# A stack of recurrent and attention layers on one core: the softmax's weights move from a PSUM bank into SBUF, and the LSTM's gate inputs get that bank for themselves

## The chip, the cores and the metric

The kernel runs on 1 core of a Trainium2 chip. The metric is the device time of one execution in microseconds (us), as the median of several runs. A core has TensorE (PE in the profile), VectorE (DVE), ScalarE (ACT), GpSimd (POOL) and SyncE (SP), which here only issues transfers. The on-chip memories are SBUF and PSUM. The kernel uses all eight PSUM banks, each of 128 partitions x 512 floats.

## The reference

A sequence of 64 steps, 64 samples and 256 features goes through four layers, and each layer's output is added to its input. All of it is float32.

```python
x = x + rnn(x, h0=cond, Wx0, Wh0, b0)              # h = tanh(h @ Wh + x_t @ Wx + b)
x = x + attention(x, cond, WQ, WK, WV, WO)          # 16 heads of 64
x = x + lstm(x, h0=cond, Wx2, Wh2, b2)              # gates i, f, o, g of 256 each
x = x + rnn(x, h0=cond, Wx3, Wh3, b3)

# attention, at each time l: one relay position from cond, and the keys at l-1, l, l+1
K = concat([ak, k[l-1], k[l], k[l+1]])
V = concat([av, k[l-1], k[l], k[l+1]])              # the keys serve as values too
alphas = softmax(q[l] . K / 8)                      # 4 weights for each head
att = sum_j alphas[j] * V[j]
out = att @ WO + bO
```

## The kernel before

The four layers run at the same time, as a pipeline over time steps. The program is written as 80 **slots** (`for slot in range(SLOTS)` on every engine). In slot s the first RNN does step s, and every later stage works on an earlier step, by a fixed offset: keys 2 slots later (`KEYS`), products of queries and keys 4 (`SCORES`), the weighted sum 6 (`MIX`), its transposition 7 (`TURN`), the output projection 10 (`OUT`), the input side of the LSTM's gates 12 (`GATE_X`), the LSTM step 14 (`LSTM`), the second RNN 16 (`RNN3`). The order on an engine is that in which its loop is written, and semaphores tie the engines together. So an instruction that waits holds up all that stands behind it on its engine.

A projection of two time steps (a pair, 128 rows) is made in two halves of 512 columns, one half in each of two slots. `exact` splits both operands into a high and a low part and makes three matmuls for each block of 128 features (lines 859 to 861), so a projection of keys, queries or gate inputs is six matmuls of 512 columns. The output projection comes in two of every four slots, those with slot mod 4 = 2 and 3, 24 matmuls of 256 columns in each, so PE has more work in these than in the others. Some slots are named below by their number: slots 41, 42, 43 and 44 are one turn of this pattern, and the trace shows it repeating every 41.5 us.

What the change touches:

- **The softmax's weights.** In a slot with an even step, `normalise` on VectorE sums the four exponentials (L657), inverts the sum (L660), writes the relay position's weight to SBUF (L663, `relay_weight`), and the weights of the three places into the PSUM bank `ps_w` (L665). `weigh`, in every slot, multiplies the three keys of 512 floats with them: L675, one instruction of 1,536 elements per partition, or two of 1,024 and 512 where the ring of keys wraps. In it one operand (the weights, each repeated 64 times) is read from PSUM and the other (`key`) from SBUF.
- **GpSimd beside it.** `weigh_relay` (L335) starts as soon as the relay's weight is there and runs in the same stretch as L675. `add_places` (L340, L342, L345) follows when L675 is done. `fold_relay` (L353), `add_rnn3` (L359), `less_condition` (L319) and the split of q (L324) are its other work. All of it reads and writes SBUF alone.
- **The gate inputs.** PE projects keys (`project_keys`) and gate inputs (`project_gates`) into one bank, `ps_k`. In each slot: keys are projected, ScalarE copies them out (`keep_keys`, L473), ScalarE writes the gates' bias into the bank (`seed_gate_x`, L425), PE adds the projection to it (L859 to L861), and ScalarE copies the result to SBUF (`keep_gate_x`, L434). Then the bank is free for the next slot's keys.
- **The LSTM's loop.** ScalarE writes the gate inputs into `ps_lstm` (L411), PE adds the recurrent product (L838), ScalarE takes the tanh (L454), VectorE makes the cell (L624, L626, L630), ScalarE its tanh (L458), VectorE the output (L635), PE transposes it (L845), and ScalarE keeps it (L463), which the next step's L838 needs.
- **The split of the gates' input.** In even slots VectorE makes `x_lo` (`split_x2`, L652), which that slot's projection of gate inputs needs. In VectorE's order it stands behind the cell and ahead of `normalise` and `weigh`.

Of the kernel before, what the change touches and what calls it, by code (L numbers as in the profile page):

```python
# [5 lines left out]
N, T, D = 64, 64, 256  # L6
HEADS, HEAD_DIM = 16, 64
E = HEADS * HEAD_DIM
P = 128
# [6 lines left out]
J = 3  # L16
# [21 lines left out]
def sequence_stack_kernel(nc, x_in, cond_in, cond2_in, gate_bias_in, rnn_bias_in, rnn_half_bias_in, q_bias_in, k_bias_in, v_bias_in, out_bias_in,  # L38
# [5 lines left out]
    with ctx:  # L44
# [40 lines left out]
        score = sb("score", [2, J + 1, HH])  # L85
        weight = sb("weight", [2, J + 1, HH])
        top = sb("top", [2, HH])
        total = sb("total", [2, HH])
# [38 lines left out]
        ps_q, ps_k, ps_lstm, ps_rnn = bank("ps_q"), bank("ps_k"), bank("ps_lstm"), bank("ps_rnn")  # L127
        ps_hid, ps_att, ps_o, ps_w = bank("ps_hid"), bank("ps_att"), bank("ps_o"), bank("ps_w")

# [249 lines left out]
        def _(act):  # L379
# [38 lines left out]
            def seed_gate_x(v):  # L418

                if v == 0:  # L420
                    act.wait_ge(ld_gate_bias, 16)
                    act.wait_ge(gate_bias_doubled, 1)
                wait(act, keys_done, min(v + GATE_X - KEYS + 1, T))
                wait(act, gate_x_kept, v)
                nc.scalar.activation(ps_k[:], gate_bias[:, v % 2], ACT.Copy).then_inc(gate_x_seeded, 1)  # L425

            def keep_gate_x(v):
                i, g = divmod(v, 2)
                if v == 0:
                    act.wait_ge(wo_lo_done, KT)  # L430
                act.wait_ge(gate_x_mm, v + 1)
                wait(act, gate_seeded, 2 * i - 1 + g)
                for s in range(2):
                    last = nc.scalar.activation(gate_x[g * N:(g + 1) * N, (2 * i + s) % 3], ps_k[s * N:(s + 1) * N],  # L434
                                                ACT.Copy)
                last.then_inc(gate_x_kept, 1)
# [95 lines left out]
            for slot in range(SLOTS):  # L532
# [34 lines left out]
                if u is not None:  # L567
                    keep_keys(u)
                v = step_of(slot, GATE_X)
                if v is not None and u is not None:  # L570
                    seed_gate_x(v)
                i = pair_ended(slot)
# [3 lines left out]
                if u is not None:  # L576
                    split_att(u)
                if v is not None:
                    keep_gate_x(v)
# [5 lines left out]
                v = step_of(slot + 1, GATE_X)  # L585
                if v is not None and step_of(slot + 1, KEYS) is None:
                    seed_gate_x(v)
# [15 lines left out]
        def _(dve):  # L603
# [10 lines left out]
            def set_relay_values():  # L614
                dve.wait_ge(nk_done, 1)
                dve.wait_ge(ld_v_bias, 16)
                nc.vector.tensor_tensor(relay_dd[:], relay_dd[:], relay_nk[:], ALU.add).then_inc(ad_done, 1)
                dve.wait_ge(ad_done, 1)
                dve.wait_ge(av_mm, 1)
                nc.vector.tensor_tensor(relay_dd[:], ps_w[:], relay_dd[:], ALU.add).then_inc(ad_done, 1)  # L620

# [33 lines left out]
            def normalise(i):  # L655
                dve.wait_ge(exp_done, i + 1)
                nc.vector.tensor_reduce(total[:], weight[:].rearrange("p s j h -> p s h j"), AX.X,  # L657
                                        ALU.add).then_inc(totalled, 1)
                dve.wait_ge(totalled, i + 1)
                nc.vector.reciprocal(scale[:], total[:]).then_inc(inverted, 1)  # L660
                dve.wait_ge(inverted, i + 1)
                wait(dve, relay_mixed, 2 * i)
                nc.vector.tensor_tensor(relay_weight[:], weight[:, :, J], scale[:], ALU.mult).then_inc(weighed, 1)  # L663
                alpha = ps_w[:, 0:2 * J * HH].rearrange("p (s j h) -> p s j h", s=2, j=J)
                nc.vector.tensor_tensor(alpha, weight[:, :, 0:J], scale[:].unsqueeze(2).broadcast_to([P, 2, J, HH]),  # L665
                                        ALU.mult).then_inc(weighed, 1)

            def weigh(u):
                i, h = divmod(u, 2)
                dve.wait_ge(weighed, 2 * i + 2)  # L670
                wait(dve, att_done, u)
                alpha = ps_w[:, h * J * HH:(h + 1) * J * HH]
                for j, n, a in places(i):
                    w = alpha[:, j * HH:(j + n) * HH]
                    last = nc.vector.tensor_tensor(by_head(mix[:, j:j + n]),  # L675
                                                   w.unsqueeze(2).broadcast_to([P, n * HH, HEAD_DIM]),
                                                   by_head(key[:, h, a:a + n]), ALU.mult)
# [112 lines left out]
        def _(pe):  # L790
# [72 lines left out]
            def project_keys(u):  # L863
# [5 lines left out]
                wait(pe, keys_done, u)  # L869
                wait(pe, gate_x_kept, min(u + KEYS - GATE_X, T))  # L870
                for k in range(KT):
# [4 lines left out]
            def project_gates(v):  # L876
# [5 lines left out]
                for k in range(KT):  # L882
                    last = exact(ps_k[:], (x2_hi[:, k], x2_lo[:, k]), (wx_hi[:, k, g], wx_lo[:, k, g]),
                                 start=False, stop=(k == KT - 1))
# [63 lines left out]
            for slot in range(SLOTS):  # L948
# [17 lines left out]
                if slot == 3:  # L966
                    pe.wait_ge(ld_wv, 16)
                    project_condition(ps_w, stage_v, av_mm)
                if slot == 4:
# [72 lines left out]
```

## Time and profile before

| | |
|---|---|
| median of 3 runs | 744.02 us (743.98 to 744.42) |
| profiled execution | 744.87 us, of which the span from first to last instruction is 743.1 us |
| mean granted TensorE clock | 0.987 of full speed |
| busy share: PE, DVE, ACT, POOL | 93%, 79%, 60%, 57% |

The share of an engine is an average over the whole span. The time belongs to stretches with different limits: the start with loads and short slots, the slots from 16 to 63 in which every layer is at work, and the end, in which only the later layers are.

### The profile page before, as it was taken

What the parts mean: (1) busy time and instruction counts of PE and PEld (TensorE: products, weight loads), DVE (VectorE), ACT (ScalarE), POOL (GpSimd) and SP (SyncE); (2) the same over time, 40 slices, a digit from 0 to 9 for tenths busy, and PEclk for the clock granted to TensorE, in tenths of its full rate; (3) what the DMA queues carried; (4) which work ended last, traced back from release to release, by engine and by line L of the source; (5) the groups of instructions that cost most, each with busy time, mean ns of one, the idle gap of its engine ahead of it and who ended that gap; (6) DMA issues with size and microseconds to landing.
All of it is one profiled execution on the core that took longest, in us unless ns stands there. A gap on an engine that the chain in (4) does not pass through costs nothing.

```text
span 743.1 us, 12936 instructions
## 1 busy us (share of the span) xinstructions
PE 688.1 (93%) x4217; PEld 471.5 (63%) x4217; DVE 587.9 (79%) x966; ACT 446.5 (60%) x1026; POOL 420.1 (57%) x452
## 2 busy tenths in 40 slices
PE   5867989999999999999999999999999999897985
PEld 2555757676666767676766767676766667564543
DVE  2679998988889897988888897988888897886221
ACT  3634365756666675757666665757566665655562
POOL 1138766755666565666566565765566675556001
PEclk9999999999999999999999999999999999999996
DMA  8932111111111121211111120212111111200000
GB/s 289 304 98 68 29 36 23 29 30 40 35 42 44 22 57 22 57 30 50 30 37 44 36 51 16 57 30 57 23 36 44 43 29 22 51 15 2 14 15 15
DMA packets 22114, 36.62 MB, mean 49 GB/s; under 512 B 3616, under 2 KB 11424, under 8 KB 21408
## 3 DMA queue, kind: packets, MB, share of 16 engines
q1 hardware_dynamic: 22048, 35.80, 18.0%
q8 instruction: 35, 0.57, 0.3%
q14 instruction: 31, 0.25, 0.1%
HBM read 13.76 MB, written 4.19 MB: 24 GB/s over the span
## 4 chain that ended last, share of the span: by engine, by line
PE 69%; DVE 11%; ACT 9%; issue 7%; DMA 3%; POOL 1%; SPq 0%; DVEq 0%; ACTq 0%; POOLq 0%
PE ps_lstm L838 14%; PE ps_k L859 7%; PE ps_k L861 6%; PE ps_k L860 6%; PE ps_rnn L809 4%; PE ps_rnn L816 4%; PE ps_o L859 4%; PE ps_o L860 4%; PE ps_o L861 4%; PE ps_att L901 3%; ACT gate_x L434 3%; PE ps_q L860 3%; PE ps_q L859 3%; PE ps_q L861 3%; DVE weighing L696 3%
## 5 line engine op out<-in xcount | busy, mean ns | idle before, releaser
L335 POOL TENSOR_TENSOR att<-relay_weight,relay_d 128x512 f32<-128x512 f32 x64 | 68.2, 1066 | 117.1 <-DVE relay_weight L663 109.9
L838 PE MATMUL ps_lstm<-lstm_wh,h 128*64 128x512 f32 x512 | 123.4, 603 | 10.0 <-ACT h L463 7.9
L696 DVE TENSOR_TENSOR weighing<-ps_q,key 128x1536 f32<-128x1536 f32 (+1 forms) x84 | 113.4, 1370 | 6.6 <-issue 2.8
L340 POOL TENSOR_TENSOR weighing<-weighing 128x512 f32<-128x512 f32 x64 | 86.0, 1343 | 56.2 <-DVE weighing L675 56.1
L675 DVE TENSOR_TENSOR weighing<-ps_w,key 128x1536 f32<-128x1536 f32 (+1 forms) x84 | 113.4, 1369 | 1.1
L703 DVE TENSOR_REDUCE score<-weighing 128x24 f32<-128x1536 f32 x64 | 112.2, 1753 | 2.2
L434 ACT ACTIVATE gate_x<-ps_k 64x512 f32<-64x512 f32 x128 | 75.9, 593 | 53.0 <-PE ps_k L861 52.1
L345 POOL TENSOR_TENSOR att<-weighing 128x512 f32<-128x512 f32 x64 | 82.1, 1282 | 9.5 <-POOL weighing L342 0.4
L342 POOL TENSOR_TENSOR weighing<-weighing,att 128x512 f32<-128x512 f32 x64 | 82.2, 1284 | 0.0
L385 ACT ACTIVATE rows<-ps_rnn 128x256 f32<-128x256 f32 (+1 forms) x80 | 27.2, 340 | 88.8 <-PE ps_rnn L816 88.6
L809 PE MATMUL ps_rnn<-rnn_w,X 128*64 128x256 f32 (+1 forms) x640 | 76.0, 361 | 0.4 <-ACT ps_rnn L397 0.4
L624 DVE SCALAR_TENSOR_TENSOR gates<-gates,cell 128x128 f32<-128x128 f32 x64 | 20.3, 318 | 68.4 <-ACT gates L454 68.4
L838 PEld LDWEIGHTS ps_lstm<-lstm_wh,h 128*64 128x64 f32 x512 | 34.1, 138 | 63.7 <-issue 38.4
L859 PE MATMUL ps_o<-att_hi,wo_hi 128*128 128x256 f32 x256 | 74.2, 290 | 0.0
L816 PE MATMUL ps_rnn<-rnn_w,hid 128*64 128x256 f32 (+1 forms) x640 | 71.7, 347 | 0.0
L319 POOL TENSOR_TENSOR xd<-X,cond 128x256 f32<-128x256 f32 x32 | 24.9, 778 | 82.7 <-DVE X L641 82.7
L860 PE MATMUL ps_o<-att_lo,wo_hi 128*128 128x256 f32 x256 | 71.5, 279 | 0.0
L861 PE MATMUL ps_o<-att_hi,wo_lo 128*128 128x256 f32 x256 | 71.3, 279 | 0.0
L859 PE MATMUL ps_k<-wx_hi,x_hi 128*128 128x512 f32 x128 | 56.4, 440 | 4.9 <-ACT ps_k L425 2.9
L359 POOL TENSOR_TENSOR X<-X,hid 128x128 f32<-128x128 f32 x64 | 31.7, 496 | 50.8 <-ACT hid L445 50.8
L859 PE MATMUL ps_q<-wq_hi,q_hi 128*128 128x512 f32 x128 | 51.4, 401 | 7.5 <-ACT ps_q L404 7.5
L859 PE MATMUL ps_k<-wk_hi,xd_hi 128*128 128x512 f32 x128 | 55.5, 434 | 0.0
(103 smaller groups left out, 1612.7 us busy)
## 6 DMA issues: line engine op xcount, KB each, us to landing
key<-key SPq DMA_DIRECT2D x128, 128.0 KB, 2.2
out<-X SPq DMA_DIRECT2D x16, 256.0 KB, 2.5
X<-x_in SPq DMA_DIRECT2D x10, 256.0 KB, 3.1
rnn_w<-rnn_in SPq DMA_DIRECT2D x2, 512.0 KB, 4.1
key<-wk_in SPq DMA_DIRECT2D x1, 1024.0 KB, 7.6
weighing<-wq_in SPq DMA_DIRECT2D x1, 1024.0 KB, 10.6
lstm_wh<-wv_in SPq DMA_DIRECT2D x1, 1024.0 KB, 12.2
X<-x_in SPq DMA_DIRECT2D x1, 1024.0 KB, 13.4
```

The source lines that it names most:

```text
L340: nc.gpsimd.tensor_tensor(mix[:, 0], mix[:, 0], mix[:, 1], ALU.add).then_inc(mix_pair, 1)
L342: nc.gpsimd.tensor_tensor(mix[:, 2], mix[:, 2], att[:, u % 2], ALU.add).then_inc(mix_pair2, 1)
L434: last = nc.scalar.activation(gate_x[g * N:(g + 1) * N, (2 * i + s) % 3], ps_k[s * N:(s + 1) * N], ACT.Copy)
L675: last = nc.vector.tensor_tensor(by_head(mix[:, j:j + n]), w.unsqueeze(2).broadcast_to([P, n * HH, HEAD_DIM]), by_head(key[:, h, a:a + n]) ...
L696: last = nc.vector.tensor_tensor(prod[:, j:j + n], ps_q[:].unsqueeze(1).broadcast_to([P, n, HALF]), key[:, h, a:a + n], ALU.mult)
L703: nc.vector.tensor_reduce(score[:, u % 2, 0:J].rearrange("p j h -> p (j h)"), by_head(prod[:]), AX.X, ALU.add).then_inc(summed, 1)
L809: nc.tensor.matmul(ps_rnn[r, cols], X[:, k, columns(t)], rnn_w[layer][:, 0, k, w], start=False, stop=False, skip_group_check=True)
L816: last = nc.tensor.matmul(ps_rnn[r, cols], hid[:, (slot + 1) % 2, k, layer * N:(layer + 1) * N], rnn_w[layer][:, 1, k, w], start=False, st ...
L838: last = nc.tensor.matmul(ps_lstm[half * N:(half + 1) * N], h2[:, k], lstm_wh[:, k, half], start=False, stop=(k == KT - 1), skip_group_che ...
L859: nc.tensor.matmul(dst, s_hi, m_hi, start=start, stop=False, skip_group_check=True)
L860: nc.tensor.matmul(dst, s_hi, m_lo, start=False, stop=False, skip_group_check=True)
L861: return nc.tensor.matmul(dst, s_lo, m_hi, start=False, stop=stop, skip_group_check=True)
```

## The change

The weights get a tensor of their own in SBUF, `alpha` (2 x 3 x 8 floats per partition). VectorE writes it there and reads it from there. The bank that they leave is renamed `ps_x`. The gates' bias, projection and copy-out use it in place of `ps_k`. Two waits go with the shared bank: ScalarE's before the bias is written (`keys_done`), and PE's before keys are projected (`gate_x_kept`). The bias is now always written at the end of the slot before, behind `keep_h2`, where until now it stood only in the slots after the last keys. The relay's value projection, which used the bank once in slot 3, uses it still.

```diff
@@ the tensors
+        alpha = sb("alpha", [2, J, HH])
-        ps_hid, ps_att, ps_o, ps_w = bank("ps_hid"), bank("ps_att"), bank("ps_o"), bank("ps_w")
+        ps_hid, ps_att, ps_o, ps_x = bank("ps_hid"), bank("ps_att"), bank("ps_o"), bank("ps_x")
@@ ScalarE: seed_gate_x and keep_gate_x
-                wait(act, keys_done, min(v + GATE_X - KEYS + 1, T))
                 wait(act, gate_x_kept, v)
-                nc.scalar.activation(ps_k[:], gate_bias[:, v % 2], ACT.Copy).then_inc(gate_x_seeded, 1)
+                nc.scalar.activation(ps_x[:], gate_bias[:, v % 2], ACT.Copy).then_inc(gate_x_seeded, 1)
...
-                    last = nc.scalar.activation(gate_x[g * N:(g + 1) * N, (2 * i + s) % 3], ps_k[s * N:(s + 1) * N],
+                    last = nc.scalar.activation(gate_x[g * N:(g + 1) * N, (2 * i + s) % 3], ps_x[s * N:(s + 1) * N],
                                                 ACT.Copy)
@@ ScalarE: the slot
                     keep_keys(u)
-                v = step_of(slot, GATE_X)
-                if v is not None and u is not None:
-                    seed_gate_x(v)
...
                 if t is not None:
                     keep_h2(t)
                 v = step_of(slot + 1, GATE_X)
-                if v is not None and step_of(slot + 1, KEYS) is None:
+                if v is not None:
                     seed_gate_x(v)
@@ VectorE: normalise and weigh
-                alpha = ps_w[:, 0:2 * J * HH].rearrange("p (s j h) -> p s j h", s=2, j=J)
-                nc.vector.tensor_tensor(alpha, weight[:, :, 0:J], scale[:].unsqueeze(2).broadcast_to([P, 2, J, HH]),
+                nc.vector.tensor_tensor(alpha[:], weight[:, :, 0:J], scale[:].unsqueeze(2).broadcast_to([P, 2, J, HH]),
                                         ALU.mult).then_inc(weighed, 1)
...
-                alpha = ps_w[:, h * J * HH:(h + 1) * J * HH]
                 for j, n, a in places(i):
-                    w = alpha[:, j * HH:(j + n) * HH]
+                    w = alpha[:, h, j:j + n].rearrange("p j h -> p (j h)")
@@ PE: project_keys and project_gates
-                wait(pe, gate_x_kept, min(u + KEYS - GATE_X, T))
...
-                    last = exact(ps_k[:], (x2_hi[:, k], x2_lo[:, k]), (wx_hi[:, k, g], wx_lo[:, k, g]),
+                    last = exact(ps_x[:], (x2_hi[:, k], x2_lo[:, k]), (wx_hi[:, k, g], wx_lo[:, k, g]),
                                  start=False, stop=(k == KT - 1))
```

On ScalarE, these are the instructions from the copy-out of the keys (`key<-ps_k`) of an odd slot in the middle of the program to the first RNN's tanh (`rows<-ps_rnn`) of the next slot, before the change:

```order
L473 ACTIVATE key<-ps_k 128x512
L425 ACTIVATE ps_k<-gate_bias 128x512
L483 ACTIVATE xd_hi<-xd 128x256
L490 ACTIVATE att_hi<-ps_att 128x512
L434 ACTIVATE gate_x<-ps_k 64x512 x2
L411 ACTIVATE ps_lstm<-gate_x 128x512
L463 ACTIVATE h<-ps_hid 128x128
L478 ACTIVATE q_hi<-X 128x256
L385 ACTIVATE rows<-ps_rnn 128x256
```

And these are the same place with the change:

```order
L473 ACTIVATE key<-ps_k 128x512
L483 ACTIVATE xd_hi<-xd 128x256
L490 ACTIVATE att_hi<-ps_att 128x512
L434 ACTIVATE gate_x<-ps_x 64x512 x2
L412 ACTIVATE ps_lstm<-gate_x 128x512
L463 ACTIVATE h<-ps_hid 128x128
L425 ACTIVATE ps_x<-gate_bias 128x512
L478 ACTIVATE q_hi<-X 128x256
L386 ACTIVATE rows<-ps_rnn 128x256
```

The write of the bias (`<-gate_bias`) has moved from behind the keys to behind `keep_h2` (`h<-ps_hid`), ahead of the next slot's tanh, and it writes for the next slot's projection.

On VectorE, this is an even slot before the change, from the split of the gates' input (`x_lo`) to the sum of the products (`score`):

```order
L652 TENSOR_TENSOR x_lo<-X,x_hi 128x256
L657 TENSOR_REDUCE total<-weight 128x16
L660 RECIPROCAL scale<-total 128x16
L663 TENSOR_TENSOR relay_weight<-weight,scale 128x16
L665 TENSOR_TENSOR ps_w<-weight,scale 128x48
L675 TENSOR_TENSOR weighing<-ps_w,key 128x1536
L696 TENSOR_TENSOR weighing<-ps_q,key 128x1536
L703 TENSOR_REDUCE score<-weighing 128x24
```

And the same with the change:

```order
L650 TENSOR_TENSOR x_lo<-X,x_hi 128x256
L655 TENSOR_REDUCE total<-weight 128x16
L658 RECIPROCAL scale<-total 128x16
L661 TENSOR_TENSOR relay_weight<-weight,scale 128x16
L662 TENSOR_TENSOR alpha<-weight,scale 128x48
L671 TENSOR_TENSOR weighing<-alpha,key 128x1536
L692 TENSOR_TENSOR weighing<-ps_q,key 128x1536
L699 TENSOR_REDUCE score<-weighing 128x24
```

Nothing has moved on VectorE. The multiplication in `weigh` now has both of its inputs in SBUF, where one of them was in PSUM. The order on PE and on GpSimd is the same before and after.

## Rows read from the trace of the kernel before

**Rows 1.** The page: busy time of each engine, then the chain by engine.

```profile
PE 688.1 (93%) x4217; PEld 471.5 (63%) x4217; DVE 587.9 (79%) x966; ACT 446.5 (60%) x1026; POOL 420.1 (57%) x452
...
PE 69%; DVE 11%; ACT 9%; issue 7%; DMA 3%; POOL 1%; SPq 0%; DVEq 0%; ACTq 0%; POOLq 0%
```

**Rows 2.** Busy time by stretch: slots 6 to 13, then 16 to 63.

```profile
49.00:105.00 56.00, 44.00 (x295) 33.86 (x295) 53.98 (x68) 26.02 (x66) 45.39 (x44) 0.97 0.20 48
127.47:625.15 497.68, 492.75 (x2930) 337.94 (x2928) 429.69 (x716) 321.45 (x720) 312.72 (x336) 1.00 0.15 38
```

**Rows 3.** Timeline of DVE, slots 41 to 45: start, duration, instruction [idle before].

```profile
387.99 0.29 DVE L624 SCALAR_TENSOR_TENSOR gates<-gates,cell 128x128 f32<-128x128 f32 x1 [0.19 <-ACT gates L454]
...
390.24 1.81 DVE L675 TENSOR_TENSOR weighing<-ps_w,key 128x1024 f32<-128x1024 f32 x2
...
397.20 0.65 DVE L732 TENSOR_TENSOR X<-X,h 128x128 f32<-128x128 f32 x1
...
399.24 0.42 DVE L652 TENSOR_TENSOR x_lo<-X,x_hi 128x256 fp32r<-128x256 f32 x1
...
400.26 0.21 DVE L665 TENSOR_TENSOR ps_w<-weight,scale 128x48 f32<-128x48 f32 x1
400.51 1.76 DVE L675 TENSOR_TENSOR weighing<-ps_w,key 128x1536 f32<-128x1536 f32 x1
...
409.09 0.29 DVE L624 SCALAR_TENSOR_TENSOR gates<-gates,cell 128x128 f32<-128x128 f32 x1 [2.22 <-ACT gates L454]
...
420.57 0.29 DVE L624 SCALAR_TENSOR_TENSOR gates<-gates,cell 128x128 f32<-128x128 f32 x1 [1.33 <-ACT gates L454]
...
423.31 1.76 DVE L675 TENSOR_TENSOR weighing<-ps_w,key 128x1536 f32<-128x1536 f32 x1
...
429.58 0.55 DVE L624 SCALAR_TENSOR_TENSOR gates<-gates,cell 128x128 f32<-128x128 f32 x1
```

**Rows 4.** Timeline of POOL in slots 41 and 42.

```profile
389.43 0.74 POOL L319 TENSOR_TENSOR xd<-X,cond 128x256 f32<-128x256 f32 x1 [0.83 <-DVE X L641]
390.12 1.10 POOL L335 TENSOR_TENSOR att<-relay_weight,relay_d 128x512 f32<-128x512 f32 x1
...
396.96 0.74 POOL L324 TENSOR_TENSOR q_lo<-X,q_hi 128x256 fp32r<-128x256 f32 x1
400.43 1.05 POOL L335 TENSOR_TENSOR att<-relay_weight,relay_d 128x512 f32<-128x512 f32 x1 [2.72 <-DVE relay_weight L663]
```

**Rows 5.** Timeline of PE: the first gate input matmul of slot 42.

```profile
400.27 0.47 PE L859 MATMUL ps_k<-wx_hi,x_hi 128*128 128x512 f32 x1
```

**Rows 6.** Timeline of DVE and POOL at two other places.

```profile
15.67 1.22 DVE L606 TENSOR_TENSOR wk_lo<-key,wk_hi 128x1024 fp32r<-128x1024 f32 x1
15.90 1.57 POOL L319 TENSOR_TENSOR xd<-X,cond 128x256 f32<-128x256 f32 x1 [15.46 <-DVE X L641]
...
637.38 1.09 POOL L335 TENSOR_TENSOR att<-relay_weight,relay_d 128x512 f32<-128x512 f32 x1
637.49 1.13 DVE L626 SCALAR_TENSOR_TENSOR gates<-gates 128x128 f32<-128x128 f32 x1
```

**Rows 7.** Groups by line and shape: busy us, mean ns | idle before.

```profile
L620 DVE TENSOR_TENSOR relay_dd<-ps_w,relay_dd 128x512 f32<-128x512 f32 x1 | 0.7, 692 | 2.2 <-PE ps_w L852 2.2
L617 DVE TENSOR_TENSOR relay_dd<-relay_dd,relay_nk 128x512 f32<-128x512 f32 x1 | 0.7, 684 | 0.0
```

**Rows 8.** Waits between 49 and 105 us: total, times, longest.

```profile
ACT ps_q L404 <- DVE weighing L696: 6.8, 3, 3.3
```

**Rows 9.** Timeline of ACT in slots 41 and 42.

```profile
387.36 0.60 ACT L454 ACTIVATE gates<-ps_lstm 128x512 f32<-128x512 f32 x1 [0.70 <-PE ps_lstm L838]
...
390.01 0.60 ACT L425 ACTIVATE ps_k<-gate_bias 128x512 f32<-128x512 f32 x1
...
396.71 0.26 ACT L450 ACTIVATE weight<-weight 128x64 f32<-128x64 f32 x1 [0.64 <-DVE weight L711]
```

**Rows 10.** Who waited for the bias writes of line 425: total us, times.

```profile
  PE ps_k L859: 2.9, 5
```

More of the change, by code:

```diff
@@ L577, in _ @@
                     split_att(u)
+                v = step_of(slot, GATE_X)
                 if v is not None:
@@ L619, in set_relay_values @@
                 dve.wait_ge(av_mm, 1)
-                nc.vector.tensor_tensor(relay_dd[:], ps_w[:], relay_dd[:], ALU.add).then_inc(ad_done, 1)
+                nc.vector.tensor_tensor(relay_dd[:], ps_x[:], relay_dd[:], ALU.add).then_inc(ad_done, 1)
             def lstm_cell(t):
@@ L967, in _ @@
                     pe.wait_ge(ld_wv, 16)
-                    project_condition(ps_w, stage_v, av_mm)
+                    project_condition(ps_x, stage_v, av_mm)
                 if slot == 4:
```

## The prediction

> **What bounds the kernel now.** I read the page's busy times and its chain first. PE is busy 93% of the span and holds 69% of the chain that ended last; VectorE has 79% and 11% [rows 1]. Then the busy times by stretch, which say where that average comes from. Between 49 and 105 us VectorE is busy for 53.98 of 56.0 us, and PE for 44.00: VectorE bounds this stretch. The waits say the same: ScalarE waits up to 3.3 us for line 696 before it can write the query bias, which PE's queries need [rows 8]. In the 48 slots from 16 to 63 it is the other way: PE is busy 492.75 of 497.68 us, VectorE 429.69 [rows 2]. Four slots take 497.68 / 12 = 41.5 us. VectorE's 68 idle us there look ample, so the third view is the timeline of one turn, slots 41 to 45, to see where they lie. They lie in two slots: line 624 waits 2.22 us for the gates in slot 43 and 1.33 us in slot 44, but 0.19 in slot 41, and in slots 42 and 45 not at all [rows 3]. So VectorE is at its limit from slot 44 through 41 to 42, and has room only in 42 to 44. What PE needs from it there is `x_lo`: line 652 ends at 399.24 + 0.42 = 399.66 in slot 42, and PE begins the projection at 400.27 [rows 3, 5]. That is 0.61 us apart. Line 675 waits for line 665 on its own engine and starts 0.04 after its end [rows 3]; between engines I allow 0.09, an estimate, which leaves 0.52 of slack.
>
> **The move of the bias write.** Line 425 takes 0.60 us on ScalarE [rows 9], and moves from behind the keys to behind `keep_h2`. What it costs there: the tanh of the first RNN, the two seeds behind it and the LSTM's gates come up to 0.60 us later, if ScalarE has no slack. It has: it waits 0.70 us for PE before the gates of slot 41, and 0.64 us before the exponentials of slot 42 [rows 9]. So 0.60 is just hidden; if that cover went, it would be 0.60 a slot at most. What it gives: PE waited for this write 5 times in all, 2.9 us together [rows 10]. The bank's other wait, PE's before the keys, shows nowhere. Part of the 2.9 lies in the first stretch, where VectorE is the bound, so I take 1 us gained, with bounds of 0 and 2.9. If VectorE gets late the move also spares the write from standing behind the late cell, and without this the loss below would be larger.
>
> **The weights in SBUF, alone.** The instruction itself should cost the same. Line 617 has both inputs in SBUF and takes 684 ns for 512 elements; line 620 has one in PSUM and takes 692 [rows 7]. 8 ns in each of 64 slots, in two pieces in some, are under 1 us of VectorE's time, most of it where VectorE has room. I take 0. The Trainium skill, "VectorE: DVE Perf Modes", section on the TRN2 errata, has a table with a fixed part of 58 cycles for SBUF to SBUF and 120 for PSUM to SBUF at 0.96 GHz; by it, an estimate, each would get 65 ns shorter and VectorE would save 4.2 us over 64 slots. The rows above show an eighth of that, and I go by them.
>
> **The weights in SBUF, beside GpSimd.** This is the term that decides. Near 637 us GpSimd's line 335 runs from 637.38 to 638.47. VectorE's line 626, whose inputs are both in SBUF and which has 128 elements, starts at 637.49 and takes 1.13 us: it ends 0.15 us after line 335. Line 624, of the same shape, takes 0.29 undisturbed [rows 3]. So it did nothing until line 335 was through. It goes the other way too: line 606 (two SBUF inputs) starts at 15.67 and takes 1.22, and line 319, started at 15.90, takes 1.57 in place of 0.74 [rows 4, 6]. Line 732 in slot 42 ends 0.15 us after line 324 in the same way [rows 3, 4]. But line 675, with its weights in PSUM, lies beside line 335 without harm: in slot 42 from 400.51 for 1.76 us, with line 335 from 400.43 to 401.48; in slot 41 from 390.24 for 1.81, with line 335 from 390.12 to 391.22 [rows 3, 4]. With `alpha` in SBUF line 675 becomes the kind that is stopped. Whether a repeated operand and 1,536 elements are stopped like 128 plain ones these rows don't show; I take it that they are. The Trainium skill, "SBUF — State Buffer", section "Who interferes with whom", says that a Vector instruction with two SBUF inputs contends with a GpSimd instruction that reads SBUF, that the second to start is blocked for the whole of the first, and that one with a single SBUF input isn't touched. By that rule the term is the one that I work out here; the rows so far agree with it.
>
> The price for one: line 335 has started first, by 0.08 us in slot 42 and 0.12 in slot 41. A stopped instruction of 128 elements ends 0.15 us after the release, about 1.1 ns an element, so 1,536 elements end 1.61 to 1.68 us after it. Slot 42: 401.48 + 1.61 = 403.09 against 402.27 before, 0.82 later. Slot 41: 391.22 + 1.68 = 392.90 against 392.05, 0.85 later. I take 0.85.
>
> **The sum, slots 16 to 63.** Slot 44: line 675 ends 0.85 late, GpSimd's additions start as much later, and all that follows on VectorE shifts with them. Line 624 of slot 45 had no idle time before it [rows 3], so slot 45 (the next turn's 41) begins 0.85 late; the 0.19 of idle is eaten by GpSimd's line 359, which shifts too. Slot 41 adds 0.85. The exponentials of slot 42 wait for VectorE, and its gates stand behind them, but these shift no more than VectorE itself. So line 652 of slot 42 ends 1.70 late, at 401.36, and PE begins at 401.45 and not 400.27: **1.18 us lost each turn**. Then slot 42's own 0.85 comes on top (2.55), against PE's 1.18: VectorE is 1.37 behind, and the 2.22 of idle ahead of slot 43 holds it. In slot 43 another 0.85 fits into the 1.33 ahead of slot 44. The loss comes once in each turn, at slots 18 to 62: 12 x 1.18 = 14.2 us.
>
> **Slots 6 to 13.** Eight instructions of line 675 (or their pairs) lie where VectorE has 2.0 us idle in all [rows 2]. Low: 8 x 0.85 - 2.0 = 4.8. High: in the odd slots there line 675 can get in ahead of line 319 (0.74 us [rows 4]), and then the split of xd, which needs 319, and line 335 behind it are some 1.6 late in place of 0.85: 4 x 0.85 + 4 x 1.6 = 9.8. I take 7.5.
>
> **The end.** Slots 64 to 69 have six more of them. In the odd ones line 335 already runs ahead, as at 637.38 [rows 6], and costs nothing new. Three of 0.85, less idle time ahead of the gates: 2, with bounds of 0 and 3.
>
> Sum: 14.2 + 7.5 + 2 - 1 = 22.7 us. The profiled execution was 744.87 us with a span of 743.1; the median is 744.02, 0.85 less, and I add the sum to the median: **767 us**, 3.1% slower.
>
> **The rivals.**
> - *The room takes most of it.* VectorE's idle share is 14% in the long stretch [rows 2]. If a stopped instruction costs less than 0.85, say 0.45 as its start overlaps the wait, each turn loses 2 x 0.45 - 0.52 = 0.4, so 12 x 0.4 + 8 x 0.45 = 8 us: 752. For it: nothing in the rows; against it: the 1.13 of line 626. 0.09.
> - *No room at all.* VectorE late in every slot, as new collisions with lines 353, 359 and 324 come on top. All 64 steps at 0.85 are 54 us, 798 us; half of the room lost, about 782. Against it: 48 x 0.85 = 41 us is less than the 68 of idle. 0.06.
> - *No contention.* A repeated operand is read once and held, so that the instruction is never stopped; it decides if the instruction still lies whole beside line 335. Then only the bias write counts: 744.0 - 1 = 743.0 us, within the 0.2% (1.5 us) that a measurement of this kernel can tell from no change. For it: none of the stopped instructions in the rows repeats an operand. Against it: the other input, `key`, is a plain one and comes from SBUF too. 0.05.
> - *Faster.* Nothing contends and PE gets all 2.9 us of its waits for the bias write back [rows 10]: 744.0 - 2.9 = 741.1 us. It is decided by whether those waits end last, which they do where PE has no other idle time, in the long stretch. Against it: they are 5 in 64, and the first stretch is VectorE's. 0.04. The fixed part of the skill's page "VectorE: DVE Perf Modes", named above, would take up to 4.2 us more.
>
> **How the numbers follow.** The forecast as worked out has 0.76. Its own range comes from 12 x (1.18 with 0.82 and 0.9 for 0.85, so 1.1 to 1.3) = 13 to 16, from 4.8 to 9.8, from 0 to 3 and from -2.9 to 0: 759 to 773, and wider for collisions that I can't place, 755 to 777. To leave no more than 2 in 10 out, I reach to 752 and 778. Slower by over 0.2% are the forecast and the first two rivals, 0.91; within it is *no contention*, 0.05; faster is 0.04.
>
> **What the changed profile would show.** Line 671 (which was 675) with a mean of about 2.6 us for 1,536 elements in place of 1.75, starting at the same distance from line 335 as before; its share of VectorE up by some 50 us. PE waiting for `x_lo` (line 650) once in each turn, a bit over 1 us, in slots with number mod 4 = 2, and a turn of 42.7 us in place of 41.5. No wait of PE for the bias write in the long stretch. The first stretch, slots 6 to 13, some 7 us longer. If line 671 keeps 1.75 us, the mechanism is wrong. If it takes 2.6 and PE doesn't wait for `x_lo`, the slack was misread.

## The result and the profile after

The changed kernel takes 767.52 us as the median of 4 runs (764.7 to 768.87), the kernel before 744.0 beside it. The ratio is 1.031, with an interval of 1.028 to 1.034. The profiled execution took 768.87 us with a span of 767.1. In short: the multiplication by the weights now has both inputs in SBUF and stands still while GpSimd's relay weighing runs. Below this is called the **stop**. VectorE gets late by it, and PE loses the time at one wait in each turn of four slots. Profile rows come from single executions, so small differences between them need not be those of the medians.

The page of the changed kernel, busy times and chain. PE has kept its work and lost share; VectorE is now on a third of the chain, where it was on a ninth [rows 1].

```profile
PE 691.7 (90%) x4217; PEld 471.6 (61%) x4217; DVE 644.0 (84%) x966; ACT 439.7 (57%) x1026; POOL 428.7 (56%) x452
...
PE 38%; DVE 35%; issue 12%; ACT 6%; POOL 4%; DMA 3%; SPq 0%; DVEq 0%; POOLq 0%; ACTq 0%
```

Where the time went is told by stretches. First the kernel before, cut at the first RNN's tanh of slots 6, 16 and 64 (columns: stretch, its us, then busy us of PE, its weight loads, DVE, ACT and POOL):

```profile
43.13:127.47 84.34, 70.61 (x467) 53.63 (x469) 78.54 (x107) 41.12 (x103) 60.12 (x59) 0.98 0.16 38
...
625.15:743.10 117.95, 94.89 (x614) 60.09 (x610) 61.28 (x121) 63.36 (x160) 41.43 (x48) 0.93 0.07 19
```

Then the changed kernel, cut at the same places:

```profile
44.16:134.89 90.73, 72.84 (x467) 54.46 (x469) 83.63 (x105) 41.52 (x103) 66.61 (x58) 0.96 0.16 36
134.89:646.64 511.75, 492.90 (x2930) 337.77 (x2928) 472.47 (x715) 314.72 (x720) 313.43 (x335) 1.00 0.15 37
646.64:767.10 120.46, 95.03 (x614) 58.37 (x610) 68.84 (x123) 62.73 (x159) 42.73 (x51) 0.94 0.07 18
```

Slots 16 to 63 took 497.68 us [rows 2] and take 511.75: 14.07 more, 1.17 a turn of four slots, with the same PE work (492.75 and 492.90) and 42.8 us more on VectorE. Slots 6 to 15 take 6.4 us more, the end 2.5. The missing 1.0 of the 24.0 us between the spans lies ahead of slot 6, where the changed kernel's profile shows a granted clock of 0.96 and the other's 1.00. The 6.4 us are a loss of 7.3 in slots 6 to 13 and a gain of 0.9 in slots 14 and 15 (21.55 us against 22.44, both at a granted clock of 1.00). Slots 6 to 13, before and after:

```profile
43.13:105.03 61.90, 48.48 (x323) 37.02 (x325) 58.64 (x74) 28.29 (x72) 45.42 (x44) 0.97 0.18 44
```

```profile
44.16:113.34 69.18, 51.29 (x325) 38.01 (x327) 63.21 (x74) 28.74 (x74) 52.95 (x45) 0.95 0.17 39
```

The multiplication, by shape (busy us, mean ns). It took 1,752 ns for 1,536 elements; the write of the weights, 210 ns into PSUM, takes 201 into SBUF.

```profile
L671 DVE TENSOR_TENSOR weighing<-alpha,key 128x1536 f32<-128x1536 f32 x44 | 109.9, 2497 | 2.0 <-POOL att L346 1.2
L671 DVE TENSOR_TENSOR weighing<-alpha,key 128x1024 f32<-128x1024 f32 x20 | 39.7, 1985 | 0.3
```

VectorE's timeline in slots 41 to 45, the rows that answer to [rows 3]:

```profile
405.50 2.66 DVE L671 TENSOR_TENSOR weighing<-alpha,key 128x1024 f32<-128x1024 f32 x2
...
415.39 0.42 DVE L650 TENSOR_TENSOR x_lo<-X,x_hi 128x256 fp32r<-128x256 f32 x1
...
416.62 2.58 DVE L671 TENSOR_TENSOR weighing<-alpha,key 128x1536 f32<-128x1536 f32 x1
424.77 0.29 DVE L622 SCALAR_TENSOR_TENSOR gates<-gates,cell 128x128 f32<-128x128 f32 x1 [1.31 <-ACT gates L454]
...
436.29 0.29 DVE L622 SCALAR_TENSOR_TENSOR gates<-gates,cell 128x128 f32<-128x128 f32 x1 [1.08 <-ACT gates L454]
...
446.11 0.55 DVE L622 SCALAR_TENSOR_TENSOR gates<-gates,cell 128x128 f32<-128x128 f32 x1
```

GpSimd's and PE's rows beside them:

```profile
405.39 1.09 POOL L336 TENSOR_TENSOR att<-relay_weight,relay_d 128x512 f32<-128x512 f32 x1
...
416.55 1.04 POOL L336 TENSOR_TENSOR att<-relay_weight,relay_d 128x512 f32<-128x512 f32 x1 [2.70 <-DVE relay_weight L661]
...
415.86 0.49 PE L855 MATMUL ps_x<-wx_hi,x_hi 128*128 128x512 f32 x1 [1.31 <-DVE x_lo L650]
```

These rows show the whole mechanism. Line 336 starts 0.07 us ahead of line 671, as before, and takes its usual 1.04; line 671 ends at 419.20, 1.61 after line 336's end at 417.59. PE stands still for 1.31 us until `x_lo` is there, and only in slot 42: in slots 43 and 44 VectorE still waits for the gates, 1.31 and 1.08 us. The chain of waits through slot 42 goes over VectorE from the products of slot 41 to `x_lo` and only then to PE (start, us, what):

```profile
410.20 1.77 DVE score L699
...
413.42 0.59 DVE X L728
...
414.51 0.30 DVE cell L628
414.83 0.32 ACT gates L458
...
415.39 0.43 DVE x_lo L650
415.81 0.04 issue
415.86 0.49 PE ps_x L855
```

And the wait by its total, in slots 16 to 63: once in each of the 12 turns (total us, times, longest us).

```profile
PE ps_x L855 <- DVE x_lo L650: 15.0, 12, 1.3
```

### The profile page after: what moved, and what is told of

Its sections match the earlier page's. It is cut to its first block, busy times and chain, and to the rows that moved or that the text cites. A ratio compares the mean times of both kernels' runs of the same rounds, so it can differ in the third digit from the quotient of the medians.

```text
span 767.1 us, 12873 instructions
## 1 busy us (share of the span) xinstructions
PE 691.7 (90%) x4217; PEld 471.6 (61%) x4217; DVE 644.0 (84%) x966; ACT 439.7 (57%) x1026; POOL 428.7 (56%) x452
## 4 chain that ended last, share of the span: by engine, by line
PE 38%; DVE 35%; issue 12%; ACT 6%; POOL 4%; DMA 3%; SPq 0%; DVEq 0%; POOLq 0%; ACTq 0%
PE ps_lstm L834 8%; DVE weighing L692 7%; DVE weighing L671 7%; DVE score L699 4%; PE ps_rnn L805 4%; PE ps_o L855 3%; PE ps_o L856 3%; PE ps_o L857 3%; PE ps_rnn L812 3%; DVE att_lo L715 3%; DVE cell L628 2%; DVE gates L622 2%; PE ps_x L855 2%; DMA key<-key 2%; ACT gates L458 2%
## 5 line engine op out<-in xcount | busy, mean ns | idle before, releaser
L671 DVE TENSOR_TENSOR weighing<-alpha,key 128x1536 f32<-128x1536 f32 (+1 forms) x84 | 162.2, 1949 | 2.3 <-POOL att L346 1.2
L834 PE MATMUL ps_lstm<-lstm_wh,h 128*64 128x512 f32 x512 | 123.9, 605 | 10.8 <-ACT h L463 7.5
L336 POOL TENSOR_TENSOR att<-relay_weight,relay_d 128x512 f32<-128x512 f32 x64 | 73.4, 1146 | 106.6 <-DVE relay_weight L661 99.3
L434 ACT ACTIVATE gate_x<-ps_x 64x512 f32<-64x512 f32 x128 | 75.8, 592 | 48.6 <-PE ps_x L857 47.6
L855 PE MATMUL ps_x<-wx_hi,x_hi 128*128 128x512 f32 x128 | 56.5, 441 | 17.3 <-DVE x_lo L650 16.1
L320 POOL TENSOR_TENSOR xd<-X,cond 128x256 f32<-128x256 f32 x32 | 28.9, 903 | 65.0 <-DVE X L639 65.0
L458 ACT ACTIVATE gates<-cell 128x128 f32<-128x128 f32 x64 | 19.9, 310 | 62.3 <-DVE cell L628 62.3
```

What stands on the lines that cost most here:

```text
L671: last = nc.vector.tensor_tensor(by_head(mix[:, j:j + n]), w.unsqueeze(2).broadcast_to([P, n * HH, HEAD_DIM]), by_head(key[:, h, a:a + n]) ...
L834: last = nc.tensor.matmul(ps_lstm[half * N:(half + 1) * N], h2[:, k], lstm_wh[:, k, half], start=False, stop=(k == KT - 1), skip_group_che ...
L855: nc.tensor.matmul(dst, s_hi, m_hi, start=start, stop=False, skip_group_check=True)
```

## The experiments

### Each part alone

**The weights in SBUF alone**, on the kernel before: the gate inputs stay in the keys' bank and the bias write behind the keys.

```diff
+        alpha = sb("alpha", [2, J, HH])
...
-                alpha = ps_w[:, 0:2 * J * HH].rearrange("p (s j h) -> p s j h", s=2, j=J)
...
-                    w = alpha[:, j * HH:(j + n) * HH]
+                    w = alpha[:, h, j:j + n].rearrange("p j h -> p (j h)")
```

> The kernel before, with the softmax's weights in SBUF and nothing else changed: the gate inputs still share the keys' bank, and the bias is written behind the keys. Theory (line 671 and GpSimd's line 336 stop one another): the whole loss is there, and the bias write stands behind the late cell in slots 4k+2, where it ends about 1.63 us late in place of 1.18, so 767.5 + 12 x 0.45 = 773 us, at least 767. Rival (the moved bias write costs the time on ScalarE): no loss, 744 us. Rival (half and half): about 756.

773.92 us, ratio 1.042 (1.038 to 1.045). The whole loss is in this part, and some 6 us more. In the long stretch PE waits for the bias write, which stands behind the late cell:

```profile
PE ps_k L858 <- ACT ps_k L426: 18.5, 24, 1.0
```

**The bank without the moved write**: the changed kernel, with the bias written behind the keys.

```diff
                     keep_keys(u)
+                v = step_of(slot, GATE_X)
+                if v is not None and u is not None:
+                    seed_gate_x(v)
...
-                if v is not None:
+                if v is not None and step_of(slot + 1, KEYS) is None:
                     seed_gate_x(v)
```

> The changed kernel, own bank for the gate inputs, weights in SBUF, but the bias is written behind the keys as before the change. Theory: with VectorE late, the bias write behind the late cell is the later of the two things that PE waits for; 773 us as for the weights alone in SBUF, so that moving the write is worth some 5 us and the bank by itself nothing. Rival (the moved write costs ScalarE time ahead of the tanh): below 767, towards 744.

773.99 us, 1.042 (1.039 to 1.045): the bank alone is worth nothing, and moving the write is worth 773.99 - 767.52 = 6.5 us once VectorE is late.

### How much GpSimd's work beside the multiplication matters

**Half of the relay's weighing**: line 336 does 256 of the 512 elements, and the rest of the relay's contribution is left out.

```diff
-                w = relay_weight[:, h].unsqueeze(2).broadcast_to([P, HH, HEAD_DIM])
+                w = relay_weight[:, h, 0:HH // 2].unsqueeze(2).broadcast_to([P, HH // 2, HEAD_DIM])
...
```

> The changed kernel, with the relay position weighed for only half of each row (256 of 512 elements on GpSimd's line 336; the other half of its contribution is left out). Theory: the stop follows the length of line 336. It falls from 1.05 to about 0.6 us, the multiplication of 1,536 elements from 2.50 to about 2.1 us, and the loss of a turn from 2 x 0.85 less the slack of about 0.5 to 2 x 0.4 less the same slack, so more than in half: 752 us, between 748 and 757. Rival (a fixed price of the SBUF operand): multiplication 2.5 us and 765 us or more.

754.19 us, 1.014 (1.012 to 1.016). The multiplication of 1,536 elements takes 2,121 ns and line 336 takes 691:

```profile
L671 DVE TENSOR_TENSOR weighing<-alpha,key 128x1536 f32<-128x1536 f32 x44 | 93.3, 2121 | 0.8
...
L336 POOL TENSOR_TENSOR att<-relay_weight,relay_d 128x256 f32<-128x256 f32 x64 | 44.2, 691 | 112.2 <-DVE relay_weight L661 104.6 <-DVE alpha L662 7.6
```

The excess over 1,752 ns falls from 745 to 369 ns, by 50%; the loss falls from 23.5 to 10.8 us, by 54%, and PE's wait for `x_lo` in the long stretch from 15.0 to 4.6 us. The loss is taken against the kernel before without this cut; the smaller cut of the next pair shows that the cut can gain some time by itself.

**One head of eight**, 64 of 512 elements, in the changed kernel, and **the same cut in the kernel before**. The rest of the relay's contribution is left out in both. (All these cut kernels set `att` to zero once, ahead of the first slot.) This cut takes `relay_weight[:, h, 0:1]` where the run above takes `0:HH // 2`.

> The changed kernel, with the relay position weighed for one head of eight (64 of 512 elements; the rest of its contribution is left out), so that GpSimd has almost nothing beside the multiplication. Theory: the multiplication takes 1.75 to 1.85 us, PE does not wait for x_lo, and the time is that of the kernel before with the same cut, within 3 us. Rival (some part of the loss has another cause in the change): more than 5 us above it.

> The kernel before with the same cut (64 of 512 elements of the relay's weighing, the rest left out). Control for the run of the changed kernel with this cut. With the weights in PSUM the weighing lay beside the multiplication without harm, so little is to be had: 740 to 744 us, the gain from small VectorE instructions that it stopped at the start and the end.

743.55 us (ratio to the kernel before 0.9998, 0.998 to 1.001) and 741.01 us (0.997, 0.996 to 0.9985). With GpSimd's relay weighing nearly gone, 21 of the 23.5 us are gone. The multiplication takes 1,845 ns. But 2.5 us stay between the two medians. The stretches show a loss and a gain in it: slots 6 to 15 take 88.76 us against 82.03, 6.7 more, and the long stretch 3.7 less. The two profiled spans differ by 5.0 us, so 2.0 more lie ahead of slot 6 and behind slot 63. And 0.9 of the 6.7 lie in slots 14 and 15, where PE is busy throughout and the granted clock is 0.93 in the changed kernel's profile and 1.00 in the other's. Slots 6 to 13 differ by 5.8. The long stretch:

```profile
133.01:627.07 494.06, 490.19 (x2930) 337.67 (x2928) 434.45 (x715) 317.66 (x721) 277.50 (x334) 1.00 0.16 38
```

```profile
125.38:623.16 497.78, 492.91 (x2930) 338.09 (x2928) 428.58 (x715) 321.34 (x720) 276.21 (x334) 1.00 0.15 38
```

The first row is the changed kernel's, the second the other's. In the early slots there is also the stop in the other direction. In the changed kernel with the cut, line 671 is first and GpSimd's `xd` (line 320, alone 0.73 us) has to wait for it (rows of both engines):

```profile
54.24 1.76 DVE L671 TENSOR_TENSOR weighing<-alpha,key 128x1536 f32<-128x1536 f32 x1
57.06 1.28 DVE L644 TENSOR_TENSOR xd_lo<-xd,xd_hi 128x256 fp32r<-128x256 f32 x1 [1.06 <-ACT xd_hi L483]
...
54.37 2.22 POOL L320 TENSOR_TENSOR xd<-X,cond 128x256 f32<-128x256 f32 x1 [0.23 <-DVE X L639]
56.55 0.29 POOL L336 TENSOR_TENSOR att<-relay_weight,relay_d 128x64 f32<-128x64 f32 x1
```

Line 320 ends at 56.59, 0.6 after line 671; ScalarE splits it; VectorE has stood idle for 1.06 us, and its line 644 is then stopped in turn by GpSimd's first addition.

The gain in the long stretch is the bias write's. In slot 42 of the kernel before, the write ends at 400.12, and the first gate input matmul starts at 400.27 [rows 5], 0.73 us after the start of the transposition ahead of it. `x_lo` was there at 399.66.

```profile
399.54 0.60 PE L901 MATMUL ps_att<-identity,att 128*128 128x128 f32 x4
...
399.52 0.60 ACT L425 ACTIVATE ps_k<-gate_bias 128x512 f32<-128x512 f32 x1
```

In the changed kernel with one head the matmul starts 0.43 us after the transposition's start:

```profile
403.28 0.60 PE L897 MATMUL ps_att<-identity,att 128*128 128x128 f32 x4
403.71 0.49 PE L856 MATMUL ps_x<-wx_hi,x_hi 128*128 128x512 f32 x1
```

So PE stood still for 0.30 us on the bias write in this turn. The other turns are alike: in the kernel before, the matmul starts 0.14 or 0.15 us after the write's end in all twelve. 12 x 0.30 = 3.6 us, the 3.7 that the long stretch gains. The rows of waits listed only 0.2 us of it, in one turn; the rest went under "issue".

### Does the order on GpSimd get around it?

**The relay's weighing behind the first addition**, in the changed kernel and in the kernel before. There it lies beside the products of queries and keys, which have one input in PSUM.

```diff
             def add_places(u):
                 pool.wait_ge(mix_done, u + 1)
                 nc.gpsimd.tensor_tensor(mix[:, 0], mix[:, 0], mix[:, 1], ALU.add).then_inc(mix_pair, 1)
+                weigh_relay(u)
...
-                    weigh_relay(u)
                     add_places(u)
```

> The changed kernel, with GpSimd's relay weighing (line 336) behind its first addition, where it lies beside the products of queries and keys, which have one input in PSUM. Theory (the stop by line 336): the multiplication of 1,536 elements falls back from 2.50 us on average to 1.75, PE's waits for x_lo go, and most of the 23.5 us come back; GpSimd's additions end 1.05 us later, which can stop small VectorE instructions at the slot's turn, so 750 us, between 744 and 757. Rival (an input in SBUF makes the multiplication slower by itself): it keeps about 2.5 us, and the time stays at 765 or above.

> The kernel before, weights in PSUM, with GpSimd's relay weighing behind its first addition, as in the run where that order was tried with the weights in SBUF (774.2 us). Theory (that order costs by itself, since GpSimd's additions end 1 us later and stop VectorE's small instructions at the turn of the slot; the SBUF weights cost nothing there): about the same loss with the weights in PSUM, 770 to 780 us, with the subtraction ahead of the exponentials at 0.9 us on average in place of 0.37. Rival (the SBUF weights still cost in that order): 744 to 755 us.

774.16 us (1.042, 1.039 to 1.045) and 774.5 us (1.042, 1.040 to 1.043). The first is a miss of the time: I had forecast 750, and at most 757. The multiplication did go back, to a mean of 1,790 ns, 37 more than in the second run. That difference is not the input's place: in slots 18 to 62 every one takes 1.74 to 1.76 us in both runs, and five others in the first run are still stopped (1.97 to 2.30). But GpSimd's additions end 1 us later and now stop VectorE's small instructions with two SBUF inputs at the end of the slot. The changed kernel in this order:

```profile
L671 DVE TENSOR_TENSOR weighing<-alpha,key 128x1536 f32<-128x1536 f32 x44 | 78.8, 1790 | 2.1 <-POOL att L347 1.4
...
L728 DVE TENSOR_TENSOR X<-X,h 128x128 f32<-128x128 f32 x64 | 46.7, 729 | 14.4 <-ACT h L463 14.4
...
L707 DVE TENSOR_TENSOR weight<-score,top 128x64 f32<-128x64 f32 x32 | 29.5, 921 | 1.1
```

The subtraction ahead of the exponentials takes 0.92 us and not 0.48, the last addition of the LSTM 0.73 and not 0.48. One of the subtractions starts behind GpSimd's last addition, which ends at 415.31, and ends with it:

```profile
414.02 1.29 POOL L347 TENSOR_TENSOR att<-weighing 128x512 f32<-128x512 f32 x1
414.24 1.15 DVE L707 TENSOR_TENSOR weight<-score,top 128x64 f32<-128x64 f32 x1
```

PE waits for `x_lo` again in each turn of the long stretch, 18.8 us in all. The second run, with the weights in PSUM, has the same small stops (0.97 us for the subtraction in place of 0.37, 0.77 for the addition in place of 0.48) and loses 31 us. So the order costs that much by itself, and with it the place of the weights makes no difference to the time.

### Where VectorE's lateness reaches PE

**`x_lo` ahead of the LSTM's gates and cell** in slots 42, 46, and so on, in the changed kernel and in the kernel before. ScalarE and VectorE both get the two conditions.

```diff
-                if pair_begins and slot >= T:
+                if pair_begins and (slot >= T or slot % 4 == 2):
                     split_x2(v // 2)
...
-                if pair_begins and slot < T:
+                if pair_begins and slot < T and slot % 4 != 2:
                     split_x2(v // 2)
```

> The changed kernel, with both halves of the split of the gates' input ahead of the LSTM's gates and cell in slots 4k+2 (42, 46, ...). The stop of line 671 stays. Theory (PE loses its time at the wait for x_lo, once in each turn, and the rest of VectorE's lateness finds room in slots 4k+3 and 4k): the 12 waits of 1.25 us go, 767.5 - 12 x 1.05 = 755 us, multiplication still at 2.5 us. Rival (VectorE bounds the long stretch as a whole): the waits move to another place and the time stays within 2 us of 767.5.

> The kernel before with x_lo ahead of the LSTM's gates and cell in slots 4k+2. Control for the run of the changed kernel with this order. PE didn't wait for x_lo there, so the theory expects no change, 744 us within 1.5. Rival (the order gains by itself, whatever the weights): 740 or less.

753.8 us (1.015, 1.010 to 1.019), against 767.5, with the stop as large as ever:

```profile
136.42:632.92 496.50, 492.15 (x2930) 336.71 (x2928) 475.24 (x715) 313.70 (x721) 312.74 (x335) 1.00 0.16 38
...
L671 DVE TENSOR_TENSOR weighing<-alpha,key 128x1536 f32<-128x1536 f32 x44 | 110.1, 2503 | 2.0 <-POOL att L346 1.2
```

VectorE is busy 475 us in the long stretch, as many as in the changed kernel, and yet the stretch takes 496.5, 1.2 less than before the change. The last run below has this order too and took 497.88 us there, so that 1.2 isn't a gain to count on. Either way, all of its 14 us were lost at that one wait. The control took 747.08 us (1.006, 1.003 to 1.008), where I had forecast no change, within 1.5: by itself the order costs 3.4 us, since it delays the cell by `x_lo`'s 0.42 and the bias write behind the cell with it. PE's wait for that write there:

```profile
PE ps_k L859 <- ACT ps_k L425: 5.0, 12, 0.5
```

With the write moved this price is not paid.

### The first stretch

**The products ahead of the multiplication in slots below 14**, in the changed kernel with `x_lo` ahead, and in the kernel before.

```diff
+                if slot < LSTM and u is not None:
+                    products(u)
                 if w is not None:
                     weigh(w)
...
-                    products(u)
+                    if slot >= LSTM:
+                        products(u)
```

> The changed kernel with x_lo ahead of the cell (753.8 us as it was run), and besides with the products of queries and keys (line 692, one input in PSUM) ahead of the multiplication (line 671) in the slots below 14, so that GpSimd's xd (line 320) and relay weighing (line 336) lie beside the products. The steady slots are left. Theory (between slots 6 and 16 the multiplication stops xd, which takes 2.2 us in place of 0.73, and VectorE then waits for its split; this and the stop by line 336 are the 8.6 us that this stretch still loses): xd back at 0.73, the stretch shorter by 3 to 8 us, 748 us in all, 745 to 752; GpSimd's additions come later and may stop other small ones, which is why not all of it. Rival (the stretch is longer for another cause, such as the bias write's place): 753 us or more.

> The kernel before with the same order in the slots below 14. Control: with the weights in PSUM nothing was stopped there by the multiplication, so only the cost of GpSimd's later additions is left: 744 to 749 us.

Both missed: 760.33 us (1.024, 1.019 to 1.028), 6.5 slower than without it, and 754.64 us (1.015, 1.012 to 1.018). The multiplication comes later, GpSimd's additions with it, and PE's transposition waits for them. Waits in slots 6 to 15 of the first of the two:

```profile
PE ps_att L898 <- POOL att L346: 10.3, 4, 3.3
```

In the kernel before with this order it is 11.5 us. This order moves the trouble and tells nothing of the 8.6 us that slots 6 to 15 still lose with `x_lo` ahead (92.91 against 84.34), so I took the stop away there in another way.

**The first three pairs' weights in PSUM.** The bank `ps_x` is idle until slot 12, so the changed kernel with `x_lo` ahead can keep the weights of slots 6 to 11 in it. The first bias write waits for the multiplication of slot 11.

```diff
+        def alphas(i):
+            if i < 3:
+                return ps_x[:, 0:2 * J * HH].rearrange("p (s j h) -> p s j h", s=2, j=J)
+            return alpha[:]
...
                     act.wait_ge(gate_bias_doubled, 1)
+                    act.wait_ge(mix_done, 6)
```

> The changed kernel with x_lo ahead of the cell (753.8 us), and the weights of the first three pairs (slots 6 to 11) in the bank ps_x, which the gate inputs do not need before the end of slot 11; all later weights in SBUF. Theory (the 8.6 us that the stretch from slot 6 to 16 lost there come from the multiplication and GpSimd stopping one another): six of the eight multiplications in it are free again, so about 6 us come back, 748 us, between 745 and 750, and the rest is the last two and the end. If it comes below 743.7 it beats both kernels, since the steady slots were already 1 us shorter. Rival (the bank or the moved bias write costs in that stretch): 752 us or more.

748.64 us (1.0076, 1.006 to 1.009). Slots 6 to 15 take 86.01 us against 92.91 without it and 84.34 in the kernel before: 6.9 of 8.6 us come back. Not all of that is the stop: 1.6 of the 6.9 lie in slots 14 and 15, where PE is busy throughout and the granted clock is 1.00 in this profile and 0.94 in that of the run without it. In slots 6 to 13 5.3 of 8.0 us come back, at 0.97 against 0.90, and the medians differ by 5.2. The cleanest comparison is with the kernel before, in slots 6 to 11, at the same granted clock. With the weights of these slots in PSUM the two take the same time, so nothing else in the change costs time there:

```profile
43.13:89.26 46.13, 35.93 (x243) 27.52 (x243) 43.76 (x55) 17.92 (x49) 33.97 (x33) 0.96 0.19 47
```

```profile
42.56:88.77 46.21, 35.92 (x243) 27.55 (x243) 43.81 (x55) 18.42 (x50) 33.95 (x33) 0.96 0.20 47
...
42.56:128.57 86.01, 70.78 (x467) 53.45 (x469) 80.07 (x104) 41.34 (x104) 60.48 (x58) 0.98 0.17 38
```

The first row is the kernel before's, the others this run's. Slots 12 and 13, whose weights are in SBUF, take 18.45 us here and 15.77 in the kernel before.

No version that does the whole computation beats the kernel before. The weights for all slots in PSUM beside a bank for the gate inputs weren't tried. All eight banks are taken, and if the free columns of another one could hold them stays open.

## Why the prediction was right, step by step

- **The price of one stop: right.** 0.82 to 0.85 us by my working; slot 42's multiplication takes 2.58 for 1.76, 0.82 more, and ends 1.61 after line 336, as worked out. The 1.61 itself doesn't follow from the 1.1 ns an element that stands beside it, which gives 1.69. The multiplications of the kernel before do give it: 1,218 ns for 1,024 elements and 1,752 for 1,536 are 1.04 ns an element, and 1,536 of them 1.60 us. That a repeated operand and 1,536 elements are stopped like 128 plain ones was an assumption, and the half and one-head runs show it.
- **The sum of the long stretch: right**, 14.2 us forecast and 14.07 measured, at the place named, slots 18 to 62. The run with `x_lo` ahead shows that no other wait carried it, as the loss there is gone with that wait.
- **The slack of 0.52 us between `x_lo` and PE: wrong in its reading.** PE didn't start at 400.27 because that was its time, but because the bias write had ended at 400.12. Without that it could have begun 0.30 earlier, so `x_lo` had some 0.2 us of slack. In the one-head run, where the write is long done, PE starts 0.05 to 0.13 us after `x_lo`'s end. The sum came out because I took the new start less the old one, in which the two cancel.
- **The moved write's gain, 1 us: mis-sized.** The groups of waits list 2.9 us, of which only 0.2 lie in the long stretch, and I cut that to 1. In the long stretch it is 3.7 us where VectorE isn't late, and 6.5 us in all where it is. That it would spare the write from standing behind the late cell was said, but not priced.
- **Slots 6 to 13: right.** 7.5 us forecast, 69.18 - 61.90 = 7.3 measured. In three of the four odd slots xd takes 1.7 to 2.2 us, as the upper bound described. The gain of 0.9 us in slots 14 and 15 was no term of the sum.
- **The end: 2 forecast, 2.5 measured.**
- **767 us against 767.52 is closer than the terms are, and that is partly luck.** The terms' sum was 22.7; the medians differ by 23.5 and the profiled spans by 24.0. The 1 us that I subtracted for the moved write lay in the 14.2 already. The 1.0 ahead of slot 6, at the lower granted clock, and 0.5 more at the end were not forecast either. Against these stand the 0.9 us gained in slots 14 and 15 and 0.2 less in slots 6 to 13.
- Of the rivals, *no contention* and *faster* fall with the multiplication's 2,497 ns, *the room takes most of it* with PE's 12 waits, *no room at all* with VectorE's idle 1.31 and 1.08 us in slots 43 and 44. My statement of what the trace would show gave 2.6 us as the mean; it is 2.5, since line 671 runs free (1.75 us) in slot 6 and in a few odd slots at the start and at the end.

The Trainium skill, "SBUF — State Buffer", section "Who interferes with whom", says that the order of issue decides who is blocked. The runs agree in both directions: VectorE's 2.58 us behind line 336 in the changed kernel, and GpSimd's 2.22 for 0.73 behind line 671 in the run with one head. The Trainium skill, "VectorE: DVE Perf Modes", section on the TRN2 errata, gives the SBUF form a fixed part that is shorter by 62 cycles, an estimated 65 ns at its 0.96 GHz. Undisturbed, in slot 42 of the two runs with the relay's weighing later, the multiplication takes 1.76 us with the weights in SBUF as in PSUM, so no such gain is seen here.

## What to carry to other kernels

Before an operand is moved from PSUM to SBUF, look at what GpSimd does in the same stretch: a VectorE instruction with one input in PSUM runs beside it, and the same one with both in SBUF waits it out, or makes it wait. Price it by the overlap and not by the instruction, and follow the lateness to the place where an engine with less room waits, since it may be lost at one wait in four slots and be recovered by moving one small instruction. And where a matmul starts right behind two things, check both ends in the timeline: a gap that the waits call "issue" can be a wait for the other.

## What was not expected of the hardware

GpSimd, when it is the second, can lose more than VectorE: xd took 2.2 us for 0.73, since the multiplication that it waits for is itself 1.76 us long, and VectorE then waited 1.06 us for what GpSimd should have made. And a stop that is avoided by reordering GpSimd's work comes back elsewhere: 1 us later on GpSimd cost the kernel before 31 us and the changed kernel 6.6 us more than it had lost already, through instructions of 64 and 128 elements.
